# Bias terms, context transposes and the second layer norm's normalisation moved in the first stage of a two-layer transformer kernel

### Which function is being tuned?

```python
# block 1: autocorrelation attention, x and ctx are [32, 64, 128]
q = layernorm(x) @ Wq + bq;  k = ctx @ Wk + bk;  v = ctx @ Wv + bv
corr = irfft(rfft(q) * conj(rfft(k)))          # along the 64 tokens, each channel
weights, delay = top_k(corr, 4);  p = softmax(weights)
agg = sum_i roll(v, delay_i) * p_i
x = x + agg @ Wo + bo
# block 2: router of 8 experts, 2 chosen for each token, on layernorm(x)
logits = layernorm(x) @ wg
x = x + expert_mix(layernorm(x))
# block 3: softmax attention over ctx, with keys ctx @ Wk1 + bk1 and values ctx @ Wv1 + bv1
# block 4: a mix of 8 of 32 adapter matrices, W[ids]
```

### What was edited?

- The bias of q and k enters by one bf16 matmul of 512 columns ahead of their projections, in place of one matmul behind each; k's projection now stands beside q's in one bank, and v's in another, behind them, without a bias.
- v's bias is multiplied by Wo once, in step 2, added to the output bias, and GpSimd adds the sum to x group by group.
- The copies of the context are gone, and its transposes for block 3 stand in the key and value steps behind the first stage.
- GpSimd, not VectorE, normalises the second layer norm.
- The gathers of adapter rows start in steps 3 to 5, not 0 to 2.
- All steps of the first and the last stage are unrolled in the program.

```diff
-        def sweep(eng, step, lag, last=GROUPS):
-            for j in range(lag + 1):
-                step(j, j)
-            with eng.Fori(lag + 1, last) as j:
-                step(j, lag + 1)
-            for j in range(last, GROUPS + lag):
+        def sweep(step, lag):
+            for j in range(GROUPS + lag):
                 step(j, j)
...
 # GpSimd
             def step(j, k):
-                if k < LAST:
-                    pool.wait_ge(s_dft, j + 1)
-                    copy_ctx(j + 1)
                 if k == 1:
                     deviation(2)
+                if on(k, 2):
+                    pool.wait_ge(s_xh, j - 1)
+                    if k == 2:
+                        pool.wait_ge(s_vo_ev, 1)
+                    pool.tensor_tensor(tiles(x_all, j - 2), tiles(x_all, j - 2),
+                                       vo_b[:].unsqueeze(1).to_broadcast([P, PER, D]), ALU.add).then_inc(s_xb, 1)
                 if on(k, 3):
                     pool.wait_ge(s_var2, j - 2)
-                    pool.tensor_tensor(rstd2[:], ve2[:], neghalf[:, 0:PER], ALU.pow).then_inc(s_rstd2_ok, 1)
-                if isinstance(k, int) and k < 3:
+                    pool.tensor_tensor(rstd2[:], ve2[:], neghalf[:, 0:PER], ALU.pow)
+                    if k > 3:
+                        pool.wait_ge(s_xT2, j - 3)
+                        pool.wait_ge(s_xh2_out, 16 * (j - 3))
+                    pool.drain()
+                    for t in range(PER):
+                        last = pool.tensor_scalar(xh2_g[:, t, :], x1_all[:, PER * (j - 3) + t, :],
+                                                  mv2[:, t, 0:1], rstd2[:, t:t + 1], ALU.subtract, ALU.mult)
+                    last.then_inc(s_xh2, 1)
+                if 3 <= k < 6:
+                    if k == 3:
...                     # gather of the adapter biases
-                    for i in range(3 * k, min(3 * k + 3, PICKS)):
+                    for i in range(3 * (k - 3), min(3 * (k - 3) + 3, PICKS)):
                         pool.indirect_dma_start(out=a_rows[:, i, :], ...
...
 # ScalarE
-                if on(k, 0):
-                    act.wait_ge(s_ctxT, j + 1)
-                    act.activation(tiles(kT_all, j), bank[4][:, GC:2 * GC]..., ACT.Copy).then_inc(s_ctxT_ev, 1)
...
-                    q, v = bank[2][:, 0:GC], bank[2][:, GC:2 * GC]
+                    q, v = bank[2][:, 0:GC], bank[1][:, 0:GC]
...                     # three copies of q
+                    act.wait_ge(s_proj, j + 1)
...                     # three copies of v
+            def turned_ctx(j):
+                act.wait_ge(s_ctxT, j + 1)
+                act.activation(tiles(kT_all, j), bank[1 - j % 2][:, 0:GC]..., ACT.Copy).then_inc(s_ctxT_ev, 1)
+            turned_ctx(0)
             def keys_values(k):
+                if k < LAST:
+                    turned_ctx(k + 1)
...
 # TensorE
-                            pe.matmul(o, agg_g[:, 2 * t:2 * t + 2, :]..., wo0[:], start=True, stop=False)
-                            last = pe.matmul(o, at_all[:], bias3[:, 3 * D:4 * D], start=False, stop=True)
+                            last = pe.matmul(bank[6][:, GC + t * D:GC + (t + 1) * D],
+                                             agg_g[:, 2 * t:2 * t + 2, :]..., wo0[:], start=True, stop=True)
...
-                    for n, spec, w, part in ((0, 0, wq0[:], 2), (1, 1, wv0k0[:, 0:D], 0)):
-                        for t in range(PER):
-                            o = bank[2][:, (PER * n + t) * D:(PER * n + t + 1) * D]
-                            pe.matmul(o, xcf_g[:, spec, t, :], w, start=True, stop=False)
-                            last = pe.matmul(o, at_dc[:], bias3[:, part * D:(part + 1) * D], start=False, stop=True)
-                    last.then_inc(s_qv, 1)
+                    pe.matmul(bank[2][:, :].rearrange("p (n t d) -> p n t d", n=2, t=PER), at_dc[:],
+                              bias3[:, 0:2 * D].rearrange("p (n d) -> p n d", n=2).unsqueeze(2).to_broadcast(
+                                  [P, 2, PER, D]), start=True, stop=False, skip_group_check=True)
+                    for n, w in ((0, wq0[:]), (1, wv0k0[:, D:2 * D])):
+                        for t in range(PER):
+                            last = pe.matmul(bank[2][:, (PER * n + t) * D:(PER * n + t + 1) * D], xcf_g[:, n, t, :], w,
+                                             start=False, stop=True, skip_group_check=True)
+                    last.then_inc(s_qv, 1)
...                     # v: as k was, from wv0k0[:, 0:D] into bank[1], no bias
...
+            def turn_ctx(j):
+                if j == 1:
+                    pe.wait_ge(s_cT_ev, 1)
+                if j > 1:
+                    pe.wait_ge(s_ctxT_ev, j - 1)
+                for t in range(PER):
+                    last = pe.transpose(bank[1 - j % 2][:, t * P:(t + 1) * P], ctx_all[:, PER * j + t, :], ident)
+                last.then_inc(s_ctxT, 1)
+            turn_ctx(0)
             def keys_values(k):
+                if k < LAST:
+                    turn_ctx(k + 1)
                 if k < GROUPS:
+                    pe.wait_ge(s_ctxT_ev, k + 1)
...
 # VectorE
-                if not last_steps(k):
-                    normalise()
...
                 if on(k, 0):
-                    v.wait_ge(s_proj, j + 1)
+                    v.wait_ge(s_qv, j + 1)
                     v.wait_ge(s_q_ev, j + 1)
...
+                    if k > 3:
+                        v.wait_ge(s_xh2, j - 3)
                     for t in range(PER):
                         v.bn_aggr(mv2[:, t, :], st2[:, t, :])
...
-                    split_biases(1)              # 384 columns
+                    split_biases(1)              # 256 columns
+                    v.wait_ge(s_bv0_in, 32)
+                    v.tensor_scalar(bvo_rep[:], ident, 0.0, bv0_c[:], ALU.mult, ALU.add).then_inc(s_bv0_rep, 1)
+                if k == 2:
+                    v.wait_ge(s_vo, 1)
+                    v.tensor_tensor(vo_b[:], bank[7][:, 0:D], vo_b[:], ALU.add).then_inc(s_vo_ev, 1)
```

More of the change, by code:

```diff
@@ L138, in build @@
         wg_s = sb("wg_s", [P, EXPERTS])
[L139 to L143, removed]
+        biasf = sb("biasf", [P, 4 * D])
+        bhi = sb("bhi", [P, 4 * D], BF16)
+        bmid = sb("bmid", [P, 4 * D], BF16)
+        bres = sb("bres", [P, 4 * D])
+        bias3 = sb("bias3", [P, 4 * D], BF16)
         at_dc = sb("at_dc", [P, P], BF16)
@@ L158, in build @@
         xh_g = sb("xh_g", [P, PER, D])
-        ctx_g = sb("ctx_g", [P, PER, D])
         xcf_g = sb("xcf_g", [P, 2, PER, P])
@@ L235, in build @@
         b_sel = sb("b_sel", [P, D])
+        vo_b = sb("vo_b", [P, D])
+        bvo_rep = sb("bvo_rep", [P, P])
+        bv0_c = sb("bv0_c", [P, 1])
         a_idx = sb("a_idx", [P, PICKS], I32)
@@ L296, in build @@
         s_bset = sem("s_bset")
-        s_ctx_copied = sem("s_ctx_copied")
+        s_bv0_in = sem("s_bv0_in")
+        s_bv0_rep = sem("s_bv0_rep")
+        s_vo = sem("s_vo")
+        s_vo_ev = sem("s_vo_ev")
+        s_xb = sem("s_xb")
         s_var1 = sem("s_var1")
@@ L322, in build @@
         s_var2 = sem("s_var2")
-        s_rstd2_ok = sem("s_rstd2_ok")
         s_xh2 = sem("s_xh2")
@@ L429, in _ @@
                 sp.dma_start(rows35[32 + i:33 + i, :], b.unsqueeze(0)).then_inc(s_rows_in, 16)
+            sp.dma_start(bv0_c[:], bv0.unsqueeze(1)).then_inc(s_bv0_in, 16)
+            sp.dma_start(vo_b[:], bo0.partition_broadcast(P)).then_inc(s_bv0_in, 16)
             for w, dst in ((Wq1, wq1), (Wk1, wk1), (Wv1, wv1), (Wo1, wo1)):
@@ L468, in _ @@
             pool.wait_ge(s_pset, 1)
-            for i, b in ((3, bo0), (4, bo1), (5, beta0)):
+            for i, b in ((2, bo1), (3, beta0)):
                 pool.dma_start(biasf[0:65:32, i * D:(i + 1) * D], b.partition_broadcast(3)).then_inc(s_b1_in, 16)
@@ L475, in _ @@
             pool.wait_ge(s_c_in, 16)
[L477 to L480, removed]
             def deviation(part):
@@ L512, in step @@
                                                 ).then_inc(s_ag, 16)
-            sweep(pool, step, 3, LAST)
+            sweep(step, 3)
             pool.wait_ge(s_place, 1)
@@ L573, in _ @@
             act.wait_ge(s_pset, 1)
-            for i, b in ((0, bv0), (1, bk0), (2, bq0)):
+            for i, b in ((0, bq0), (1, bk0)):
                 act.dma_start(biasf[0:65:32, i * D:(i + 1) * D], b.partition_broadcast(3)).then_inc(s_b0_in, 16)
@@ L612, in step @@
                     act.activation(exp_g[:], diff_g[:], ACT.Exp).then_inc(s_exped, 1)
-                if on(k, 0):
-                    act.wait_ge(s_ctxT, j + 1)
-                    act.activation(tiles(kT_all, j), bank[4][:, GC:2 * GC].rearrange("p (t k) -> p t k", t=PER),
-                                   ACT.Copy).then_inc(s_ctxT_ev, 1)
                 if on(k, 4):
@@ L642, in step @@
                                    ACT.Copy).then_inc(s_logit_ev, 1)
-            sweep(act, step, 4, LAST)
+            sweep(step, 4)
             act.wait_ge(s_cT, 1)
@@ L652, in _ @@
```

(74 more changed lines are left out.)

3 lines of the change are left out of this document (removed).

### Where does the old version spend its time?

How to read it: one execution, slowest core, us unless ns; L and a number is a source line. 1 busy time by engine, 2 the same in 40 slices (tenths; PEclk the granted TensorE clock), 3 DMA queues, 4 the chain that set the end, 5 groups by cost and what they waited for, 6 DMA issues and landing times.

```text
span 256.1 us, 4381 instructions
## 1 busy us (share of the span) xinstructions
PE 197.2 (77%) x1177; PEld 151.3 (59%) x1177; DVE 139.7 (55%) x602; ACT 118.7 (46%) x297; POOL 111.0 (43%) x129
## 2 busy tenths in 40 slices
PE   7668799999785983849999999995004585789873
PEld 2468699888564862734677776675002363566652
DVE  3687688887974788780111011111044578898760
ACT  2566787775312351334333455433002444688742
POOL 7168411011121029787655442000678788842320
PEclk9997999999996597576999999999655559999999
DMA  7869960000001000011312222111111111210011
GB/s 226 240 170 333 303 234 24 20 20 20 20 22 44 0 3 3 20 42 45 95 46 72 72 72 72 41 41 41 34 56 44 51 44 41 63 41 22 23 42 41
DMA packets 19547, 18.21 MB, mean 71 GB/s; under 512 B 2444, under 2 KB 15946, under 8 KB 19402
## 3 DMA queue, kind: packets, MB, share of 16 engines
q1 hardware_dynamic: 17080, 13.27, 17.2%
q0 software_dynamic: 2432, 4.73, 6.5%
q10 hardware_dynamic: 18, 0.00, 0.0%
HBM read 13.81 MB, written 4.19 MB: 70 GB/s over the span
## 4 chain that ended last, share of the span: by engine, by line
PE 35%; issue 23%; POOL 20%; DVE 7%; DMA 4%; SPq 4%; ACT 3%; DVEq 2%; POOLq 0%; ACTq 0%
PE bank L941 12%; PE bank L951 11%; POOL y_all L541 8%; POOL h_g L518 3%; POOL rstd L556 2%; PE bank L932 2%; POOL xr_g L530 2%; PE bank L1026 1%; DMA xr_g<-expert_rows_in,row_of 1%; PE bank L979 1%; SPq L422 1%; PE bank L996 1%; POOL rstd L499 1%; POOL a_rows L509 1%; ACT xh_g L702 1%
## 5 line engine op out<-in xcount | busy, mean ns | idle before, releaser
L541 POOL DMA_INDIRECT y_all<-expert_rows_out,from_slot x32 | 30.8, 963 | 33.2 <-DMA expert_rows_out<-y_g 24.5
L530 POOL DMA_INDIRECT xr_g<-expert_rows_in,row_of x32 | 33.4, 1045 | 19.3 <-PE bank L932 9.9
L685 ACT ACTIVATE h_g<-bank,cols 128x512 f32<-128x512 f32 x32 | 22.0, 688 | 33.6 <-PE bank L941 33.6
L941 PE MATMUL bank<-xrT_g,w_g 128*128 128x512 f32 x64 | 31.1, 632 | 0.9 <-ACT xrT_g L678 0.9
L951 PE MATMUL bank<-w_all,h_g 128*128 (+1 forms) x256 | 29.9, 275 | 0.0
L951 PEld LDWEIGHTS bank<-w_all,h_g 128*128 128x128 f32 x256 | 29.3, 192 | 0.5 <-issue 0.5
L499 POOL TENSOR_TENSOR rstd<-ve,cst 128x2 f32<-128x2 f32 x8 | 5.6, 699 | 42.2 <-DVE ve L1195 42.2
L1328 DVE TENSOR_TENSOR y_g<-bank,b_b 128x512 f32<-128x512 f32 x8 | 5.5, 692 | 31.7 <-PE bank L951 31.7
L702 ACT ACTIVATE xh_g<-x_all,nmr,rstd 128x128 f32<-128x128 f32 (+1 forms) x32 | 13.5, 482 | 19.4 <-DVE nmr L1367 19.4
L941 PEld LDWEIGHTS bank<-xrT_g,w_g 128*128 128x128 f32 x64 | 12.4, 205 | 14.1 <-issue 13.9
L556 POOL TENSOR_TENSOR rstd<-ve,cst 128x2 f32<-128x2 f32 (+2 forms) x12 | 12.4, 1034 | 17.4 <-DVE ve L1404 17.3
(11 more groups left out here) (219 smaller groups left out, 527.9 us busy)
## 6 DMA issues: line engine op xcount, KB each, us to landing
w_all<-in_L_ffn_w SPq DMA_DIRECT2D x1, 2048.0 KB, 11.4
expert_rows_out<-y_g SPq DMA_DIRECT2D x8, 256.0 KB, 2.6
mask_i<-in_mask_Bx1xS_ik SPq DMA_DIRECT2D x1, 1024.0 KB, 7.9
expert_rows_in<-xh_g SPq DMA_DIRECT2D x8, 128.0 KB, 1.8
out<-fin_g SPq DMA_DIRECT2D x8, 128.0 KB, 1.8
ctx_all<-in_ctx SPq DMA_DIRECT2D x1, 768.0 KB, 7.4
cst<-in_constants SPq DMA_DIRECT2D x1, 576.0 KB, 4.2
x_all<-in_x SPq DMA_DIRECT2D x2, 256.0 KB, 3.5
```

The lines of the kernel that those rows point to most:

```text
L530: pool.indirect_dma_start(out=xr_g[:, e % 2, c, :], out_offset=None, in_=xbuf, in_offset=bass.IndirectOffsetOnAxis(ap=row_of[:, e * SC + c ...
L541: pool.indirect_dma_start(out=y_all[:, t, k, :], out_offset=None, in_=ybuf, in_offset=bass.IndirectOffsetOnAxis(ap=from_slot[:, k, t:t + 1 ...
L685: act.activation(h_g[:, c, :], bank[1 + c][:, :], ACT.Gelu, bias=cols35[:, bass.ds(HC * e + c, 1)]).then_inc(s_gelu, 1)
L941: pe.matmul(bank[1 + c][:, :], w1_g[:, c * P:(c + 1) * P], xrT_g[:], start=True, stop=True).then_inc(s_f1, 1)
```

### How long did it take before?

| what | value |
|---|---|
| time, median of 3 executions | 258.49 us (258.41 to 259.35) |
| span of the profiled execution, first to last instruction | 256.1 us |
| busy TensorE matmul / weight load | 197.2 us / 151.3 us |
| busy VectorE / ScalarE / GpSimd | 139.7 / 118.7 / 111.0 us |
| mean granted TensorE clock | 0.879 |

### Did it help?

The kernel now needs 4.0% more time.

The changed kernel takes 270.26 us (median of 4 executions, 268.16 to 271.44) against 258.92 us (258.41 to 260.79) for the kernel before: a ratio of 1.0395 with a 95% interval of 1.0328 to 1.0462. By the ratio that is 10.2 us slower; the two medians lie 11.3 us apart. The profiled execution took 270.75 us, its span is 269.0 us against 256.1 us.

The account below looks back on a forecast made before the run. It took a nearly always busy TensorE and a loop through VectorE, GpSimd and TensorE to fill the first stage's 7.2 us step; -3.5 - 2 - 1 + 1.4 + 2 = -3.1 gave about 255.4 us; predicted 255.3, between 250.5 and 258.8.

Parts of the forecast that it names:

- A loop runs from the variance to the next product of q and k, and GpSimd adds 0.3 to 0.6 us to it.: First stage, steps 4 to 7: transpose waits for two GpSimd tensor_scalars, up to 0.78 us each, adding about 0.3 to 0.6 us.
- The shorter projections return 0.3 us.: First stage, steps 4 to 7: shorter projections on the loop give back 0.3 us of what GpSimd's normalisation adds.
- So nothing is to be had from steps 4 to 7, and 1.4 us is lost to the gathers.: Steps 4 to 7 gain nothing; gathers now put into step 3 delay the next power, a loss of about 1.4 us.
- The gain is in steps 0 to 3, 5.5 us.: First stage, steps 0 to 3: 3.5 us gained without the early gathers, and 2 us more from steps 2 and 3.
- The 3.5 us for the gathers: Steps 0 to 3: gathers held up GpSimd's power until 20.19, with VectorE waiting behind it; without them 3.5 us gained.
- TensorE's saved work, 1.1 us a step, is worth 2 us in steps 2 and 3.: Fewer bias matmuls and transposes take about 1.1 us from a step; steps 2 and 3, bounded by TensorE, gain 2 us.
- The steps that empty the pipeline save 1 us.: End of the first stage: the steps that empty the pipeline save about 1 us.
- The transposes ahead of the counts cost 2 us.: Behind the stage: four context transposes with evictions, about 0.5 us each, precede the count matmuls; routing starts some 2 us later.
- The way to the other side: Slower case: GpSimd's normalisation over 1 us a tile lengthens steps 4 to 7 by about 1 us each, 260 us; slower 0.15.

### Why was the prediction wrong?

The main cause is that GpSimd's normalisation lies on a loop that then sets the pace of steps 4 to 7 of the first stage. With the normalisation put back on VectorE alone, the changed kernel took 262.24 us, not 270.26 us, 7 us less by the ratios; added alone to the kernel before (with unrolled steps) it cost 8.6 us. These two differences and those below are uncertain by 2 to 3 us. The second cause is one matmul, of v's bias with Wo, at the head of TensorE's step 2, where TensorE waited 4.34 us for it: moved behind the step's projections it gave 5.3 us back. With both put right the kernel took 257.91 us, a ratio of 0.9949 to the kernel before.

The prediction was 255.3 us, between 250.5 and 258.8, and likely faster. Point by point:

- **"A loop runs from the variance to the next product of q and k, and GpSimd adds 0.3 to 0.6 us to it."** That is the loop of the changed kernel, where the product starts 0.08 us behind ScalarE's last copy of q, and the term was too small. From the variance to the transpose 2.02 us became 3.04 us, +1.02. The pair of operations took 1.58 us against 0.60 on VectorE, as forecast (0.79 us each), but the handover from GpSimd to VectorE (0.34 us) was not saved: between the power and the normalisation GpSimd now sat idle for 0.35 to 0.43 us in steps 3, 5 and 6, and for 1.07 us in step 4. The Trainium skill ("GPSIMD Engine Reference", section 4.1, Engine selection) puts GpSimd about 2 times behind for operations with two inputs and roughly at line rate for those with one. Here the pair of operations with one tensor and two scalars per partition took 2.6 times as long, and the measurement decides. In the kernel before it was not this loop that set the pace, but VectorE's own program: its only wait in a step was the 0.97 us for GpSimd's power, and the way through TensorE was less than 0.1 us shorter. So of the 1.02 us only the time that the shorter projections returned, some 0.3 us, and this slack were not paid.
- **"The shorter projections return 0.3 us."** In the changed kernel, 0.37 us from the transpose to the product (3.20 to 2.83 us). With both causes put right this leg was 3.31 us and they returned nothing, since VectorE's program sets the pace there.
- **"So nothing is to be had from steps 4 to 7, and 1.4 us is lost to the gathers."** This is the step that failed most. The net of the loop was +0.65 us a step, and in one step the wait for GpSimd grew to 2.96 us, after which TensorE ran at its lower clock and the step took 9.5 us. The four steps cost 4.7 us together. The gathers were at most a part: with the matmul of v's bias later and the gathers moved out of the stage the long step went, and the steps were still 7.9 to 8.2 us; with GpSimd's normalisation alone in the kernel before one step took 9.95 us with no gather near.
- **"The gain is in steps 0 to 3, 5.5 us."** It was a loss of 3.9 us. The diff shows the wait for the replicated bias as TensorE's first act in step 2 and the bias split ahead of what it waits for; the prediction never priced that wait of 4.34 us. Even with the matmul moved, and VectorE normalising, the first variance came at 36.64 us against 36.86. The 3.5 us for the gathers was mis-sized: VectorE had waited only 0.75 us for the power that they held back (21.90 us in the trace before). In the kernel with both causes put right VectorE's maxima of step 2 came 1.4 us earlier than before (23.84 against 25.24); the rest of the gain did not come, since TensorE next waited 2.53 us for VectorE, with its clock falling at 28.2 us.
- **"TensorE's saved work, 1.1 us a step, is worth 2 us in steps 2 and 3."** The first variance shows none of it, and steps 4 to 7 gained nothing by it either: the kernel with both causes put right has 7.0, 7.1, 7.0 and 7.3 us a step, the kernel before with unrolled steps and all bias matmuls and transposes 7.0, 7.0, 7.0 and 6.9. TensorE's busy time in such a step was 6.30 us against 6.96 us. TensorE was busy for 9.7 to 10 us of every 10 from 30 to 60 us in the kernel before, and did not set the pace. VectorE's own program did in both of the kernels compared here, with one wait in a step, of 0.73 to 0.76 us for GpSimd's power.
- **"The steps that empty the pipeline save 1 us."** They lost 2.8 us (15.7 against 12.9 us), with the clock at its lower level from about 78 us on. It was not GpSimd's normalisation: in the kernel before with unrolled steps the stretch took 13.8 us with it and 13.7 us without, and with VectorE normalising and the early wait left in it was as long as in the changed kernel, 16.1 us. With both causes put right it was 13.7 us. The two long ones had the lower clock for most of the stretch, those of 13.7 and 13.8 us only for a part of it; why the clock stayed low stays open.
- **"The transposes ahead of the counts cost 2 us."** VectorE waited 0.89 us for the counts, and the way from its first operation on the logits to the scan of the counts was 9.04 us against 8.07 us before; in the kernel with both causes put right it was 8.46 us, 0.4 us longer. The size was off.
- **The way to the other side** was named as GpSimd taking over 1 us a tile, 260 us. It took 0.79 us a tile and the result was worse than that: the fear was tied to the operation's length and not to the loop's whole way, and the clock was left out.

On the clock, the traces show it fall within or behind each of these long waits of TensorE: 3.02, 4.34 and 2.96 us in the changed kernel, and 2.12 us with GpSimd's normalisation alone. So the first of these falls came before the wait for v's bias, and the kernel with both causes put right had the same granted clock there (0.83 from 10 to 20 us). The Trainium skill ("TensorE: Matmul & The Clock Gate", Part 1) tells of the same two levels, and that idle time of the engine brings the lower one; the trace agrees, with pairs of matmuls 0.43 us apart against 0.22 us. No run held the clock up with the wait left in, so the clock's share of the loss is not parted from the wait's.

### What carries over to other kernels?

Before moving an operation to an idle engine, walk the loop that it lies on: an operation that no list of busy times shows can still be on the way from one step's end to the next step's start, and then its length, with the handovers, is paid in each step. Price each new wait where it stands in the engine's own program, since all that is queued behind it waits too; a matmul needed once belongs behind the work that is ready. Fewer instructions on an engine that is busy for 97% of the time bring nothing when another engine's program, or a loop through other engines, has the same period.

### What did the runs show of the hardware?

- Waits of TensorE of 2.12, 2.96, 3.02 and 4.34 us cost more than themselves: the lower clock (1.2 GHz) was there at the restart or within 2 us of it, in the trace of the change and in that of GpSimd's normalisation alone, and the matmuls behind them took nearly twice as long, 1.02 to 1.06 us for a group of four in place of 0.61 us.
- GpSimd's tensor_scalar on 128x128 f32 with two scalars per partition took 0.79 us (794 ns mean of 16 in the changed kernel); in the run with the gathers behind the stage three of its pairs took 1.81 or 1.82 us in place of 1.58 us. GpSimd's power took 0.72, 1.03 and 1.64 us for 2, 4 and 8 elements in each of 128 partitions.
- GpSimd's add of 128x256 f32 with a broadcast operand took 0.76 us (mean of 8).
- Unrolling the loops of all engines changed the time of the kernel before by a ratio of 0.9966, interval 0.9928 to 1.0005.
